# A fused attention and mixture-of-experts layer: x for the residual loaded earlier, score pieces apart from each other, casts in DRAM at other places

## The chip, the cores and the metric

The program runs on the 8 cores of one Trainium2 chip, each with its own sequence of the batch; the cores exchange nothing. The time is the device time of the slowest core in microseconds (us). Engines are called PE (TensorE, matrix products), ACT (ScalarE), DVE (VectorE), POOL (GpSimd) and SP (SyncE, which only issues DMAs here). SBUF is the on-chip memory, PSUM the memory into which PE writes.

## What is computed

One layer on x of shape (8, 2048, 1024), cut to what matters:

```python
q, k, v = einsum(x, Wq), einsum(x, Wk), einsum(x, Wv)      # 16 heads of 64
p = softmax(causal(q k^T / 8))                             # over 2048 positions
x = layernorm(x + (p v) Wo)                                # the O-projection and first residual
e = argmax(softmax(x w_router)); g = max(softmax(...))     # one expert of 8 per token
x = layernorm(x + g * (relu(x w1[e]) w2[e]))               # 1024 -> 4096 -> 1024
```

## The kernel before

The kernel has two blocks, with a barrier of all engines between them.

**Block one, attention.** The 16 heads go in 8 pairs, c = 0 to 7. First come the projections of pair 0, of V and of pair 1 (the list ITEMS). Then one loop runs over 320 steps s, 40 for each pair (u = s mod 40), and every engine's code runs the same loop. In a step PE makes

- one or two score pieces of the next pair (`s_piece`, L408 and L413): products whose row maximum DVE takes (`s_max`, L569 and L572). There are 72 pieces per pair in 40 steps, and they use two PSUM buffers in turn, so that piece n waits until DVE has read piece n-2;
- the scores of this step, transposed (`softmax_scores`, L433), which ACT turns into the exponential (L548);
- the products with V for a step that lies 4 to 7 steps back (`with_v`, L449; the lag is the table AV_LAG), after POOL has cleared the part above the diagonal (L328, L333) where there is one;
- until pair 5, a part of a projection for the pair after the next (`proj`, L383).

The last pair, c = 7, has no pieces.

POOL also issues all DMAs that change the type. `cast_weights` (L248) copies half a chunk of an expert's weights from float32 in DRAM to bfloat16 in DRAM; there are 48 such casts (experts 2, 4 and 6), which the second block loads as they are. Four may be under way: cast i waits for the landing of cast i-4. POOL works in order, so whatever stands behind a waiting cast waits too, the diagonals among it. Four casts are issued ahead of the loop, and the others in the loop at u = 3, 9, 15, 21, 28 and 34. POOL reaches the cast of u = 28 or 34 as soon as the diagonals and the copies ahead of it are done; units of kind "F" (no diagonal) hold nothing. In pairs 6 and 7 POOL also loads Wo and the first three chunks of expert 0 (ring buffers 0, 1, 2). SP fills the rows of `xs` in DRAM with zeros (L367), once pair 1 is projected.

**Block two.** Its first part goes through 16 tiles of 128 tokens: O-projection on PE (L761, L764), x added by DVE (L974), layer norm (DVE L934 to L937, ACT L849 to L869), a cast to bfloat16 (DVE L979), transposes (L729, L750), router (L773), position in the expert's list, and a scatter of the row to `xs` by POOL (L685). The cast of tile i-1 stands on DVE behind the addition of tile i, and the transposes of tile i-1 stand on PE ahead of the O-projection of tile i+1. Eight buffers `x1t` hold x; the first is loaded by SP late in block one, seven by ACT at the start of block two (L856), and the others by ACT when the scatter of the tile eight back has landed (L878). POOL loads ring buffers 3, 4 and 5 at the start of block two (L668) and buffer 6 behind the scatters. The second part goes through the 8 experts (up L796, down L813), with the weights through the ring of seven buffers.

## Time and profile before

| | us |
|---|---|
| median of the 3 runs shown (1583.67 to 1600.01) | 1584.11 |
| the profiled execution, device time | 1580.42 |
| its span on the slowest core (core 1; the cores lie between 1560.7 and 1579.1) | 1579.1 |
| first exponential of pair 0 to first exponential of pair 6 (core 1) | 150.9 to 584.1 |
| pair 6, pair 7 up to the end of DVE's work | 584.1 to 651.1, 651.1 to 711.4 |
| the tiles of block two: first and last addition of x | 727.8, 854.3 |
| first product of an expert, end | 901.9, 1579.1 |
| PE busy over the span | 1344.6 (85%) |
| ACT, DVE, POOL busy | 659.8, 611.5, 261.6 |

The profile is of one execution. A row of waits says who stood still and whose work ended the wait; a row of the timeline has the start, the duration, what ran and, in brackets, the idle time ahead of it. A matmul's duration in the trace is longer than the distance at which the next one can start, since they are pipelined. The clock in a row is the share of full speed that was granted to PE.

### The profile page before, as it was taken

The numbers are of one execution on the slowest core, as the hardware profiler recorded it, in microseconds if no ns is written. First come the engines' busy times: TensorE is split into PE (matmuls) and PEld (weight loads), VectorE is DVE, ScalarE is ACT, GpSimd is POOL, SyncE is SP. The second block draws the span as 40 slices with busy tenths as digits, with TensorE's granted clock in tenths as the row PEclk, the third lists the DMA queues.
The fourth block names the chain that finished last, engine by engine and source line by source line (L and its number), as shares of the span: only waits on it lengthen the run. The fifth ranks groups of instructions, "written<-read, shape, count | busy, mean of one in ns | idle before, by whom it ended". The sixth has DMA issues, their size and how long they took to land.

```text
span 1579.1 us, 23354 instructions; the slowest of 8 cores (1560.7 to 1579.1 us)
## 1 busy us (share of the span) xinstructions
PE 1344.6 (85%) x7504; PEld 680.6 (43%) x7504; DVE 611.5 (39%) x1176; ACT 659.8 (42%) x1034; POOL 261.6 (17%) x583
## 2 busy tenths in 40 slices
PE   4799888898889887775675299999999999999995
PEld 1334444444444443322232164646464655555552
DVE  6345767666666777403466100203030303030211
ACT  1123777777777777772233040504031313222220
POOL 4103333323333331100011000001010101000100
PEclk9999999999999999987888599999999999999997
DMA  9922999998787779998974889999999999999950
GB/s 151 129 31 59 177 168 119 113 111 105 90 102 91 90 94 142 139 129 151 185 123 108 200 133 168 204 291 294 168 190 278 318 171 179 252 335 164 168 116 28
DMA packets 31336, 247.22 MB, mean 157 GB/s; under 512 B 4712, under 2 KB 4840, under 8 KB 15088
## 3 DMA queue, kind: packets, MB, share of 16 engines
q0 software_dynamic: 20688, 163.66, 68.0%
q1 hardware_dynamic: 5040, 61.52, 12.9%
q10 hardware_dynamic: 5488, 20.50, 5.5%
q8 instruction: 68, 1.11, 0.3%
q14 instruction: 52, 0.43, 0.1%
HBM read 365.17 MB, written 81.86 MB: 283 GB/s over the span
## 4 chain that ended last, share of the span: by engine, by line
PE 31%; another core or an unknown queue 8%; DMA 5%; DVE 4%; issue 3%; ACT 1%; ACTq 0%; DVEq 0%; POOL 0%; POOLq 0%
PE ps_all L813 16%; PE ps_all L796 11%; DMA arena<-x 3%; PE ps_all L764 3%; DVE arena L1024 1%; DMA arena<-xs 1%; PE ps_all L729 1%; DVE arena L934 1%; DMA xs<-arena 1%; DVE arena L935 1%; PE ps_all L806 1%; PE ps_all L761 0%; DVE arena L979 0%; ACT arena L891 0%
## 5 line engine op out<-in xcount | busy, mean ns | idle before, releaser
L569 DVE TENSOR_REDUCE arena<-ps_all 128x1 f32<-128x512 f32 (+1 forms) x512 | 328.1, 669 | 153.5 <-PE ps_all L408 107.3
L548 ACT ACTIVATE arena<-ps_all 128x1024 bf16<-128x1024 f32 x320 | 279.5, 893 | 129.2 <-PE ps_all L433 124.7
L813 PE MATMUL ps_all<-arena 128*128 128x512 bf16 x1536 | 332.9, 379 | 0.0
L905 ACT ACTIVATE arena<-ps_all,arena 128x320 bf16<-128x320 f32 x256 | 133.6, 526 | 436.2 <-PE ps_all L796 431.2
L796 PE MATMUL ps_all<-arena 128*128 128x320 bf16 x2048 | 285.8, 301 | 15.0 <-ACT arena L905 14.1
L796 PEld LDWEIGHTS ps_all<-arena 128*128 128x128 bf16 x2048 | 199.4, 98 | 101.3 <-issue 22.6
L408 PE MATMUL ps_all<-arena 128*128 128x512 bf16 (+3 forms) x640 | 193.4, 347 | 45.1 <-DVE arena L569 41.0
L813 PEld LDWEIGHTS ps_all<-arena 128*128 128x128 bf16 x1536 | 149.7, 98 | 182.7 <-issue 3.4
L433 PE MATMUL ps_all<-arena 128*128 128x512 bf16 (+3 forms) x640 | 172.4, 352 | 16.3 <-ACT arena L548 16.3
L383 PE MATMUL ps_all<-arena 128*128 128x512 bf16 x512 | 139.2, 386 | 33.3 <-DMA arena<-xt 20.9
L449 PE MATMUL ps_all<-arena 128*128 128x512 bf16 (+3 forms) x640 | 153.3, 356 | 0.2
L1024 DVE SCALAR_TENSOR_TENSOR arena<-ps_all,arena 128x1024 f32<-128x1024 f32 x24 | 30.7, 1281 | 273.5 <-PE ps_all L813 273.0
L408 PEld LDWEIGHTS ps_all<-arena 128*128 128x128 bf16 x640 | 60.1, 97 | 153.5 <-issue 123.6
L1015 DVE MEMSET arena<- 128x4 int32 x8 | 0.5, 62 | 248.2 <-DMA out<-arena 248.2
L383 PEld LDWEIGHTS ps_all<-arena 128*128 128x128 bf16 x512 | 48.4, 99 | 96.7 <-issue 49.6
L328 POOL TENSOR_SCALAR_AFFINE_SELECT arena<-arena 128x128 bf16<-128x128 bf16 x192 | 49.9, 290 | 235.8 <-ACT arena L548 235.8
L433 PEld LDWEIGHTS ps_all<-arena 128*128 128x128 bf16 x640 | 58.0, 98 | 63.7 <-issue 29.2
L729 PE MATMUL ps_all<-arena 128*128 128x128 bf16 x304 | 25.7, 235 | 69.5 <-DVE arena L979 35.4
L449 PEld LDWEIGHTS ps_all<-arena 128*128 128x128 bf16 x640 | 59.1, 99 | 50.7 <-issue 5.1
L675 POOL DMA_INDIRECT out<-arena x24 | 25.5, 1064 | 326.1 <-DVE arena L1029 325.1
L668 POOL DMA_DIRECT2D arena<-w x37 | 19.9, 538 | 348.2 <-PE ps_all L813 172.8
L764 PE MATMUL ps_all<-arena 128*128 128x512 bf16 x256 | 74.2, 442 | 0.0
(124 smaller groups left out, 1010.1 us busy)
## 6 DMA issues: line engine op xcount, KB each, us to landing
arena<-w POOLq DMA_DIRECT2D x40, 2048.0 KB, 27.7
wcb<-w POOLq DMA_DIRECT2D x48, 1024.0 KB, 22.8
arena<-wcb SPq DMA_DIRECT2D x24, 2048.0 KB, 24.5
xs<-arena SPq DMA_DIRECT2D x8, 1285.0 KB, 42.5
arena<-xs ACTq DMA_DIRECT2D x8, 1028.0 KB, 18.8
arena<-x ACTq DMA_DIRECT2D x15, 512.0 KB, 9.8
arena<-xs ACTq DMA_DIRECT2D x8, 514.0 KB, 22.3
arena<-wqk POOLq DMA_DIRECT2D x8, 512.0 KB, 15.0
```

The source lines that it names most:

```text
L328: ii = gp.affine_select(PT[s % NPT][:, at:at + 128], PT[s % NPT][:, at:at + 128], [[1, 128]], ALU.is_ge, 0.0, base=0, channel_multiplier=-1)
L383: ii = t.matmul(ps, Wqk[c % 2][:, m % 2, dc, :], XT[:, m // 2, dc, :], start=(dc == 0), stop=(dc == NDC - 1))
L408: ii = t.matmul(ps_s[n % 2][:, lo:lo + w], Qb(c, hh)[:, tq * 128:(tq + 1) * 128], Kb(c, hh)[:, p * 512:p * 512 + w], start=True, stop=(p < ...
L433: ii = t.matmul(ps_st[n % 2][:, lo:hi], Kb(c, h)[:, kt * 128:(kt + 1) * 128], Qb(c, h)[:, g * 512 + qlo:g * 512 + qhi], start=True, stop=True)
L449: ii = t.matmul(ps_av[:, qlo:qhi], VV[:, kt, c, 64 * h:64 * h + 128], PT[n % NPT][:, lo:hi], start=(kind == "D1" and i == 0), stop=(unit_l ...
L548: a.activation(PT[s % NPT][:, 0:w], ps_st[s % 2][:, 0:w], AF.Exp, bias=0.0, scale=1.0).then_inc(s_ex, 1)
L569: v.reduce_max(MX[gg % 2][:, j, 1 - h, p:p + 1], ps_s[n % 2][:, 0:w], AX.X).then_inc(s_sr, 1)
L764: ii = t.matmul(sl, ZT[:, c, i * 128:(i + 1) * 128], Wo_bf[:, c, half * 512:(half + 1) * 512], start=False, stop=(c == NHC - 1))
L796: ii = t.matmul(work_f32(w)[:, 0:CAP], ring8(n)[:, dc, (fc % 8) * 128:(fc % 8 + 1) * 128], XTe[:, dc, :], start=(dc == 0), stop=(dc == NDC ...
L813: ii = t.matmul(ps_y[q][:, half * 512:(half + 1) * 512], hT[:, fc, o:o + 128], ring8(n)[:, fc % 8, half * 512:(half + 1) * 512], start=Fal ...
L905: a.activation(hT[:, fc, :], work_f32(w)[:, 0:CAP], AF.Relu, bias=b1s[:, e, fc:fc + 1], scale=1.0).then_inc(s_wev, 1)
L1024: v.scalar_tensor_tensor(vb[q][:, :], ps_y[q], xr[:, q, 1024:1025], xr[:, q, 0:1024], ALU.mult, ALU.add).then_inc(s_yev, 1)
```

## The change

- **Pieces.** In the loop PE makes the first piece of a step, then the step's scores, then the second piece.
- **Casts.** The first four wait for V's first product, four more follow V's 24th product, all ahead of the loop; in the loop there are seven per pair in place of six, at u = 3, 9, 15, 20, 25, 30 and 35, so that the 48th stands in pair 5 (before: pair 7).
- **x.** Each of the 16 tiles has a buffer entry and a semaphore of its own. Tiles 0 to 4 are loaded by SP once all scores of pair 5 are made, 5 to 10 by ACT at the start of block two, 11 to 15 by ACT, each behind the scatter that frees its place (0, 1, 5, 6, 7).
- **Ring.** Tiles 2 to 4 lie where ring buffer 1 is, so that chunk 1 is no longer loaded in pair 6 but between the scatters of tiles 8 and 9; chunk 3 waits for x of tile 6, and chunks 4 and 5 follow the scatters of tiles 1 and 4.

```diff
@@ POOL, block one
             load_wqk(2)
+            gp.wait_ge(s_vp, 1)
             for i in range(4):
+                cast_weights(i)
+            gp.wait_ge(s_vp, 24)
+            for i in range(4, 8):
                 cast_weights(i)
...
-            ncv = 4
+            ncv = 8
...
-                if u in (3, 9, 15, 21, 28, 34) and ncv < NCV:
+                if u in (3, 9, 15, 20, 25, 30, 35) and ncv < NCV:
                     cast_weights(ncv)
...
-                if c == 6 and u == 16:
-                    gp.wait_ge(s_st, 6 * NU)
-                    gp.dma_start(wring[1], w_h[0, 1]).then_inc(s_w[1], 16)
@@ SP, block one
             s.wait_ge(s_xz, 16 * EX)
-            s.wait_ge(s_st, 7 * NU)
-            s.dma_start(x1t[0][:, 0:1024], x_t[0]).then_inc(s_x[0], 16)
+            s.wait_ge(s_pj, 64)
+            s.wait_ge(s_st, 6 * NU)
+            for k in range(5):
+                s.dma_start(x1t[k][:, 0:1024], x_t[k]).then_inc(s_x[k], 16)
@@ PE, block one
-                if c + 1 < 8:
-                    for k in pieces_of(u):
-                        s_piece(NP * (c + 1) + k)
+                pieces = [NP * (c + 1) + k for k in pieces_of(u)] if c + 1 < 8 else []
+                if pieces:
+                    s_piece(pieces[0])
                 if c < 8:
                     softmax_scores(s)
+                if len(pieces) > 1:
+                    s_piece(pieces[1])
@@ POOL, block two
-            for n in range(3, 6):
-                load_w(n)
+            gp.wait_ge(s_x[6], 16)
+            load_w(3)
             for k in range(NTC):
...
+                if k == 1:
+                    load_w(4)
+                if k == 4:
+                    load_w(5)
+                if k == 8:
+                    for b in range(2, 5):
+                        gp.wait_ge(s_sc[b], 16)
+                    load_w(1)
             load_w(6)
@@ ACT, block two
-            for k in range(1, NXB):
+            for k in range(5, 11):
                 a.dma_start(x1t[k][:, 0:1024], x_t[k]).then_inc(s_x[k], 16)
...
                 k = i + 3
-                if NXB <= k < NTC:
-                    a.wait_ge(s_sc[k % NXB], 16 * (k // NXB))
-                    a.dma_start(x1t[k % NXB][:, 0:1024], x_t[k]).then_inc(s_x[k % NXB], 16)
+                if k in X_AFTER:
+                    a.wait_ge(s_sc[X_AFTER[k]], 16)
+                    a.dma_start(x1t[k][:, 0:1024], x_t[k]).then_inc(s_x[k], 16)
```

`X_AFTER` is {11: 0, 12: 1, 13: 5, 14: 6, 15: 7}. The other lines of the diff rename buffers and semaphores, and move `xb1` and `XT1` in SBUF.

How it moves instructions, at three places. On PE, two steps of the loop in a pair below 6 stood so (L383 projection, L408 and L413 pieces, L433 scores, L449 products with V):

```order
L383 MATMUL ps_all<-arena 128x512 x3
L408 MATMUL ps_all<-arena 128x384
L413 MATMUL ps_all<-arena 128x128
L408 MATMUL ps_all<-arena 128x512
L433 MATMUL ps_all<-arena 128x256
L449 MATMUL ps_all<-arena 128x512 x2
L383 MATMUL ps_all<-arena 128x512 x3
L408 MATMUL ps_all<-arena 128x512 x2
L433 MATMUL ps_all<-arena 128x512 x2
L449 MATMUL ps_all<-arena 128x512 x2
```

and now stand so (L389 is the projection, L414 and L419 the pieces, L439 the scores, L455 the products with V):

```order
L389 MATMUL ps_all<-arena 128x512 x3
L414 MATMUL ps_all<-arena 128x384
L419 MATMUL ps_all<-arena 128x128
L439 MATMUL ps_all<-arena 128x256
L414 MATMUL ps_all<-arena 128x512
L455 MATMUL ps_all<-arena 128x512 x2
L389 MATMUL ps_all<-arena 128x512 x3
L414 MATMUL ps_all<-arena 128x512
L439 MATMUL ps_all<-arena 128x512 x2
L414 MATMUL ps_all<-arena 128x512
```

The second piece of each step has moved behind the scores; nothing else on PE has changed its place.

On POOL, from the diagonal of u = 24 to that of u = 32 of a pair, there stood (L328 and L333 diagonals, L263 to L272 copies for a later pair, L248 a cast):

```order
L328 AFFINE_SELECT arena<-arena 128x128 x3
L263 COPY arena<-arena 64x512
L266 COPY arena<-arena 64x512
L333 AFFINE_SELECT arena<-arena 128x128
L268 COPY arena<-arena 64x512
L271 MEMSET arena 1x512
L272 MEMSET arena 1x512
L248 DMA wcb<-w 128x4096
L328 AFFINE_SELECT arena<-arena 128x128 x3
```

and now stand (L335 and L340 diagonals, L251 a cast):

```order
L335 AFFINE_SELECT arena<-arena 128x128 x3
L266 COPY arena<-arena 64x512
L269 COPY arena<-arena 64x512
L340 AFFINE_SELECT arena<-arena 128x128
L251 DMA wcb<-w 128x4096
L271 COPY arena<-arena 64x512
L274 MEMSET arena 1x512
L275 MEMSET arena 1x512
L251 DMA wcb<-w 128x4096
L335 AFFINE_SELECT arena<-arena 128x128 x3
```

Two casts (of u = 25 and u = 30) stand where there was one (of u = 28), and the diagonal of u = 32 stands right behind the second.

On POOL at the start of block two there stood three chunks ahead of all scatters (L668 a chunk of weights, L685 a scatter; the last row has the first of the experts' chunks too):

```order
L668 DMA arena<-w 128x8192 x3
L685 DMA xs<-arena 16896x1028 x16
L668 DMA arena<-w 128x8192 x10
```

and now there stand (L676 a chunk, L693 a scatter):

```order
L676 DMA arena<-w 128x8192
L693 DMA xs<-arena 16896x1028 x2
L676 DMA arena<-w 128x8192
L693 DMA xs<-arena 16896x1028 x3
L676 DMA arena<-w 128x8192
L693 DMA xs<-arena 16896x1028 x4
L676 DMA arena<-w 128x8192
L693 DMA xs<-arena 16896x1028 x7
L676 DMA arena<-w 128x8192 x10
```

Two of the three chunks have moved in among the scatters, and one more, chunk 1, stands there now.

## Rows read from the trace of the kernel before

**Rows 1.** Cores view: span and mean granted clock of core 5.

```profile
core 5: 1574.2 us, clock 0.958
```

**Rows 2.** Stretches: PE, PEld, DVE, ACT, POOL busy (x instructions), clock, DMA share, GB/s.

```profile
439.50:511.80 72.30, 64.71 (x354) 30.52 (x353) 50.43 (x85) 53.61 (x72) 23.49 (x60) 1.00 0.81 96
...
584.10:651.10 67.00, 52.51 (x286) 24.11 (x283) 50.22 (x84) 48.81 (x64) 13.55 (x43) 1.00 1.00 139
651.10:711.40 60.30, 41.48 (x167) 15.95 (x165) 6.20 (x9) 46.25 (x61) 9.91 (x35) 0.86 1.01 134
...
771.30:811.00 39.70, 29.21 (x153) 12.51 (x153) 22.37 (x80) 11.51 (x24) 3.80 (x4) 0.75 0.94 144
811.00:854.30 43.30, 33.20 (x208) 14.59 (x207) 26.49 (x111) 17.26 (x36) 5.70 (x6) 0.92 0.60 123
...
901.90:1579.10 677.20, 639.79 (x3800) 363.09 (x3800) 99.61 (x164) 159.98 (x325) 43.18 (x57) 0.98 0.90 202
```

**Rows 3.** Waits of PE in pair 4 (439.5 to 511.8): total, times, longest.

```profile
PE ps_all L408 <- DVE arena L569: 4.7, 14, 0.6
```

**Rows 4.** Waits of PE in pair 6 (584.1 to 651.1).

```profile
PE ps_all L408 <- DVE arena L569: 13.5, 25, 1.8
```

**Rows 5.** Timeline of PE, two pieces of one step of pair 4.

```profile
495.82 0.38 PE L408 MATMUL ps_all<-arena 128*128 128x512 bf16 x1
496.42 0.38 PE L408 MATMUL ps_all<-arena 128*128 128x512 bf16 x1 [0.22 <-DVE arena L569]
```

**Rows 6.** Line 248 at 204 us: one cast, its issue and its landing.

```profile
L248 POOL DMA_DIRECT2D wcb<-w x1: 523/523/523, 204.3 to 204.3; - x1
...
DMA to landing us min/median/max: 40.6/40.6/40.6
```

**Rows 7.** Line 248 between 242 and 350 us: the casts issued.

```profile
L248 POOL DMA_DIRECT2D wcb<-w x10: 523/526/534, 242.2 to 348.8; - x10
```

**Rows 8.** Landing of the first of these ten, issued at 242.2.

```profile
DMA to landing us min/median/max: 32.7/32.7/32.7
```

**Rows 9.** Landing of the last of these ten, issued at 348.8.

```profile
DMA to landing us min/median/max: 15.1/15.1/15.1
```

**Rows 10.** Line 248 in pair 4 (439.5 to 511.8).

```profile
L248 POOL DMA_DIRECT2D wcb<-w x6: 523/526/534, 448.5 to 505.4; - x6
...
DMA to landing us min/median/max: 11.6/11.7/13.5
```

**Rows 11.** The barrier between the blocks: POOL's and DVE's drain, start at the end.

```profile
L241 POOLq DRAIN  x1: 21479/21479/21479, 698.7 to 698.7; - x1
...
L241 DVEq DRAIN  x1: 705/705/705, 710.7 to 710.7; - x1
```

**Rows 12.** Line 248 at 667 us: the last cast, its issue and its landing.

```profile
L248 POOL DMA_DIRECT2D wcb<-w x1: 534/534/534, 667.9 to 667.9; - x1
...
DMA to landing us min/median/max: 49.4/49.4/49.4
```

**Rows 13.** Line 974, the additions of x on core 1, and their wait for x.

```profile
L974 DVE TENSOR_TENSOR arena<-ps_all,arena x16: 1224/1225/1226, 727.8 to 854.3; 128x1024 f32<-128x1024 f32 x16
...
  DMA arena<-x: 11.4, 2
```

**Rows 14.** Line 974 on core 5.

```profile
L974 DVE TENSOR_TENSOR arena<-ps_all,arena x16: 1223/1224/1226, 727.7 to 847.7; 128x1024 f32<-128x1024 f32 x16
```

**Rows 15.** Line 589 on core 5, attention's last work on DVE.

```profile
L589 DVE TENSOR_TENSOR arena<-ps_all,arena x64: 681/689/696, 163.1 to 713.4; 64x512 bf16<-64x512 f32 x64
```

**Rows 16.** Chain that ended last: casts (L979) of three successive tiles, start and duration.

```profile
809.30 0.69 DVE arena L979
...
818.08 0.69 DVE arena L979
...
825.24 0.69 DVE arena L979
```

**Rows 17.** Line 685, the scatters of rows to xs.

```profile
DMA to landing us min/median/max: 7.0/8.2/24.5
```

33 lines of the change are left out of this document (17 added, 16 removed).

## The prediction

> **What bounds the kernel now.** I read the cores first, then stretches cut at the stages, then PE's waits inside a stage, then the landings of single DMAs, and last the chain that ended last.
>
> In the experts PE works 639.8 of 677.2 us [rows 2]; the change leaves that stage as it is, and its start only moves. In a pair below 6 no engine is full: of 72.3 us PE is busy 64.7, ACT 53.6, DVE 50.4 [rows 2]. PE is the nearest, and its largest wait is for DVE's maxima: 14 times, 4.7 us [rows 3]. The timeline shows which piece waits: the second of a step starts 0.60 us after the first, of which the trace calls 0.22 idle [rows 5]. Pieces without a wait start 0.22 apart (0.60 less 0.38, the recorded duration that the pipeline hides), so a wait recorded as 0.22 costs 0.38. I therefore add 0.16 to each recorded wait. Pair 6 has fewer products and more waits, 25 and 13.5 us [rows 4].
>
> Between the blocks nobody works for 9 us. DVE's drain ends at 711.4, POOL's begins at 698.7 and lasts 21.5 us, to 720.2 [rows 11]. The last cast, issued at 667.9, lands 49.4 us later, at 717.3 [rows 12]; the drain ends 2.9 us behind it. I read this as POOL's drain waiting for its own DMAs.
>
> In the tiles of block two the first and the last addition are 126.5 us apart, 11.4 of them spent waiting for x [rows 13]. Behind that wait the tiles also go slowly: the casts of successive tiles are 8.8 us apart, then 7.2 [rows 16], and the slow stretch has a mean granted clock of 0.75, the next one 0.92 [rows 2] (a mix of the 1.2 and 2.4 GHz levels).
>
> **The change, part by part.**
>
> *Pieces.* The second piece now stands behind the scores, so DVE has its previous maximum done sooner relative to PE. All of the wait would be 4.7 + 14 x 0.16 = 6.9 us per pair; nothing if PE then stands for ACT at the same steps. ACT's 53.6 and DVE's 50.4 us fit into 66, so I take 5 us per pair. For pair 6 the whole would be 13.5 + 25 x 0.16 = 17.5 us, but pair 7, without any piece, still takes 60.3 us against 67.0 [rows 2], so the gain is 0 to 7; I take 6. Pair 7 stays.
>
> *Casts, the price.* One more per pair, and a cast that waits holds POOL, so the question is what a cast costs the DMA engines when they are queued. Ten were issued from 242.2 to 348.8 [rows 7]; the first landed at 274.9 [rows 8], the last at 363.9 [rows 9]. In 89.0 us landed nine casts and one load of Wqk, which is half as large: 89.0 / 9.5 = 9.37 us a cast, 4.7 a Wqk. The bounds are 8.9 (Wqk counted like a cast) and 11.7, what a cast alone takes from issue to landing [rows 10], its latency included. I take 9.37, since a queue hides the latency.
>
> The Trainium skill's HBM Reference, Specifications (TRN2), gives each core some 358 GB/s of memory bandwidth. A cast reads 2.1 MB and writes 1.05, so by that page my estimate is 8.8 us a cast, and the first rival below would come true. The trace's longer 9.37 is what the sum uses.
>
> *Casts, the schedule.* The four new ones ahead of the loop lie where the DMA engines have little to do, and I cost them at nothing; if they lasted into the zero fills they would add at most four times 9.37 to the queue. In the loop seven casts and a Wqk want 7.5 x 9.37 = 70.3 us of DMA per pair. That fits into today's 72.3 but not into 67.3, the pair less 5 us. So POOL will wait, and behind it the diagonals. The tightest place is u = 30: right behind that cast stands the diagonal of u = 32, which PE needs at step 37. In pair 4 that cast is the loop's 34th and waits for the 30th. The loop's fifth, issued at 204.3, lands at 244.9 today [rows 6], with the zero fills around it, and would again. 25 casts and 4 Wqk later is 244.9 + 27 x 9.37 = 497.9; with 1.5 us for the issue and the diagonal it is 499.4. Today PE is at step 37 of pair 4 at 439.5 + 37/40 x 72.3 = 506.4 [rows 2]. The casts thus allow 7.0 us of gain by then, though PE alone could have had some 24 (4.9 pairs x 5). Behind that place only five casts remain, and none at u = 30: PE gains at its own rate, 43 steps x 5/40 = 5.4. Attention gains 7.0 + 5.4 + 6 = 18.4 us. With nothing for the pieces it is 0, with all of them and no hold 6 x 6.9 + 7 = 48.
>
> *The barrier.* POOL's last DMA is now chunk 2, issued in pair 7 at u = 4, some 50 us ahead of the end; the casts are done in pair 5. On core 1 the 8.8 us go. On core 5 the last product ends at 713.4 + 0.7 = 714.1 [rows 15] and the first addition starts at 727.7 [rows 14]: 13.6 us. On core 1 it is 7.6 us from the drain's end to the first addition (727.8 less 720.2), which stays; core 5 gains 6.0. If the drain waited for something else, 0.
>
> *x in the tiles.* Tiles 0 to 4 are there long before; 5 to 10 are issued at once, with one chunk behind them where today there are three. The 11.4 us of waits go. At 7.16 us a tile [rows 16], 15 distances are 107.4 us; with two or three tiles in the low clock where the pipeline fills, 112. Core 1 gains 14.5, core 5, with 120.0 today [rows 14], 8.0. A new wait: ACT issues x of tile 13 at tile 10 behind scatter 5, and behind ACT's wait stand the norm of tile 11 and all that follows. Scatter 5 is issued two tiles earlier, 14 us, and a scatter lands after 8.2 us in the median, 24.5 at worst, in a queue with chunks [rows 17]; chunk 5 is just ahead of it. The price is 0 to 10 us; I take 0, because ACT stands idle for the next tile's statistics anyhow. The later chunk 1 has five tiles and the way to the first expert, over 80 us, and costs nothing; were it late, an expert would wait a chunk's landing.
>
> PE stands idle for some 2 us at each tile (33.2 busy of 43.3 us, and 29.2 of 39.7), and here the trace can be read two ways: at 811 to 854 us the tiles keep 7.2 us and a mean clock of 0.92, at 771 to 811 they go at 8.8 and 0.75 [rows 2, 16]. The Trainium skill's TensorE: Matmul & The Clock Gate, section on psum-queue depth-cycling, says that short, frequent idling between groups of products is enough to make the clock swing, without any long wait. By that rule taking x's wait away would not bring the clock back; this is the third rival, which would cost 20 us of the sum. The later stretch speaks against the rule, the earlier one for it.
>
> *The sum.* The slowest core decides. Core 1: 18.4 + 8.8 + 14.5 = 41.7, to 1537.4. Core 5, 1574.2 us today [rows 1]: 18.4 + 6.0 + 8.0 = 32.4, to 1541.8. So core 5 or one like it becomes the slowest. The profiled execution was 1.3 us over its span and 3.7 us under the median of the runs shown: 1541.8 + 1.3 + 3.7 = 1546.8. I give 1546.
>
> **The rivals.**
>
> *The casts don't hold.* For it: at 8.9 us a cast, the low bound, 27 x 0.47 = 13 us more are allowed, and a diagonal's lag can hide a late cast. Against it: 9.37 is measured over ten. Attention then gains 6 x 5 + 6 = 36, that is 17.6 more: 1529. Chance 0.18.
>
> *The pieces bring nothing.* For it: ACT is busy for 53.6 of 72.3 us, with latencies between, so that PE may meet it next. Against it: the waits recorded are for DVE. Attention gains 0: 1565. Chance 0.12.
>
> *The clock stays low in the tiles.* For it and against it stand the two stretches above. 15 distances of 8.78 us [rows 16] make 131.7 in place of 112: 1566. Chance 0.11.
>
> *POOL is held far longer.* If a queued cast cost 11.7 us like a lone one [rows 10], the 34th would come 27 x 2.33 = 63 us later; PE would be 56 us late at that step in place of 7 early. Less the other gains of 5.4 + 6 + 14 us, core 5 ends 30 us later than today: 1610, slower. It decides from 10.6 us a cast (27 x 1.2 = 7 + 25.4). Against it: nine landings in a row at 9.37. Chance 0.05.
>
> **Chances and range.** The forecast has 0.50, within some 12 us; the remaining 0.04 is for what I don't see, such as a late scatter. A measurement tells this kernel from another by about 1%, 16 us: faster means under 1568, slower over 1600. Faster: 0.50 + 0.18 and 0.14 of the 0.23 of the second and third rival, which end 2 to 3 us under that bound, 0.82; slower 0.05; the rest, 0.13, within 1%. The range goes from 1520 to 1568: it takes in most of the first rival and half or more of the second and third, and leaves out 0.2.
>
> **What would show it.** Right: POOL's casts wait for casts, tens of us in all; PE waits for POOL's diagonal near step 37 of pairs 1 to 4, some 3 us each; pairs 1 to 4 take about 70 us, 5 about 67, 6 about 61; the drain ends with DVE; no addition waits for x; tiles are 7.2 us apart and the clock is above 0.9. Wrong: pairs at 67 without a wait for diagonals (first rival), pairs at 72 (second), tiles at 8.8 (third), pairs over 75 (fourth), or ACT standing at tile 10 for scatter 5.

## The result, and the profile after

The changed kernel takes 1578.18 us (median of 19 runs), the kernel before 1586.37 us on the same chip (19 runs): a ratio of 0.9945, with an interval from 0.9925 to 0.9964, or 8.7 us. Medians are over all runs; the ratios and their intervals leave out the runs in which the cores of one die ran longer at a lower clock. Forecast were 1546, between 1520 and 1568. The change is a gain that can be measured, but it lies within 1%, and the forecast missed by 32 us.

The span of the profiled execution is 1577.0 us on core 5, which the prediction had expected to become the slowest (cores: 1558.2 to 1577.0). Stretches of it, with the columns of [rows 2] (stretch, its length, busy PE, PEld, DVE, ACT and POOL, clock, DMA share, GB/s): pair 4, pair 6, pair 7, all tiles, a piece of the tiles, the experts:

```profile
432.80:503.20 70.40, 63.28 (x354) 30.82 (x353) 51.68 (x85) 53.78 (x72) 24.01 (x60) 1.00 0.99 112
572.90:635.30 62.40, 50.78 (x286) 24.05 (x285) 51.40 (x84) 48.66 (x65) 9.89 (x36) 1.00 0.80 138
635.30:693.30 58.00, 40.72 (x165) 15.90 (x163) 5.57 (x9) 45.07 (x58) 8.88 (x33) 0.85 0.19 37
702.80:853.10 150.30, 88.08 (x519) 38.40 (x518) 69.40 (x253) 42.97 (x86) 13.93 (x16) 0.83 0.83 129
756.00:783.00 27.00, 18.27 (x108) 8.05 (x108) 14.58 (x58) 8.65 (x18) 3.46 (x4) 0.87 1.15 70
898.50:1577.00 678.50, 641.64 (x3800) 364.13 (x3800) 99.63 (x164) 160.54 (x325) 43.18 (x57) 0.98 0.90 202
```

The pairs became shorter, as forecast. The DMA share of pair 7 fell from 1.01 [rows 2] to 0.19, and between 756 and 783 us it is 1.15 while only 70 GB/s are moved. The barrier (POOL's drain, DVE's drain, attention's last work on DVE; [rows 11, 15] before):

```profile
L244 POOLq DRAIN  x1: 6353/6353/6353, 683.5 to 683.5; - x1
L244 DVEq DRAIN  x1: 707/707/707, 695.6 to 695.6; - x1
L597 DVE TENSOR_TENSOR arena<-ps_all,arena x64: 675/688/695, 161.4 to 695.6; 64x512 bf16<-64x512 f32 x64
```

POOL's drain lasts 6.4 us instead of 21.5 (core 1, [rows 11]) and is over at 689.9, before DVE's. Then the additions of x (L990, before L974, [rows 14]), with what ended DVE's idle time ahead of them:

```profile
L990 DVE TENSOR_TENSOR arena<-ps_all,arena x16: 1224/1225/1225, 702.8 to 853.1; 128x1024 f32<-128x1024 f32 x16
...
  PE ps_all L780: 33.0, 12
  DMA arena<-x: 32.9, 2
```

Core 5 stage by stage, in us; the first column is the trace of before, the second the forecast:

| | before | forecast | measured |
|---|---|---|---|
| end of attention's last product | 714.1 | 695.7 | 696.3 |
| from there to the first addition | 13.6 | 7.6 | 6.5 |
| first to last addition | 120.0 | 112 | 150.3 |
| last addition to the first product of an expert | 49.6 | 49.6 | 45.4 |
| experts | 676.9 | 676.9 | 678.5 |

One line carries the miss: the tiles take 38.3 us more than forecast. Two additions stand 20.9 and 23.5 us behind the one before, 10 to 11 and 12 to 13; on the other cores too there are two such steps of 13.7 to 24.8 us. The waits of core 5 between 702 and 860 us (who waits, for whom, us, times, longest):

```profile
DVE arena L990 <- DMA arena<-x: 32.9, 2, 17.5
ACT arena L865 <- DMA xs<-arena: 26.0, 2, 20.9
```

ACT, ahead of the next step of the norm (L865), waits for a scatter, and DVE for a late tile of x. The scatters (L693) issued from 720 to 750 us and from 750 to 800 us:

```profile
L693 POOL DMA_INDIRECT xs<-arena x3: 977/987/1048, 728.7 to 742.9; - x3
...
DMA to landing us min/median/max: 5.2/7.4/9.6
```

```profile
L693 POOL DMA_INDIRECT xs<-arena x5: 946/952/979, 752.0 to 785.8; - x5
...
DMA to landing us min/median/max: 27.7/35.9/42.9
```

Scatter 5, issued at 765.9 behind chunk 5 (759.7), lands at 808.8: 42.9 us. At once ACT issues x of tile 13 (808.9), which lands at 835.6. The additions of tiles 11 and 13, and the load of x of tile 11:

```profile
802.29 1.22 DVE L990 TENSOR_TENSOR arena<-ps_all,arena 128x1024 f32<-128x1024 f32 x1 [15.37 <-DMA arena<-x]
835.69 1.22 DVE L990 TENSOR_TENSOR arena<-ps_all,arena 128x1024 f32<-128x1024 f32 x1 [17.51 <-DMA arena<-x]
```

```profile
L894 ACTq DMA_DIRECT2D arena<-x x1: 334/334/334, 767.3 to 767.3; - x1
...
DMA to landing us min/median/max: 34.9/34.9/34.9
```

So only the second long step hangs on scatter 5. Tile 11 has the place that scatter 0 had freed at 733.9; its load waited for no late scatter and was itself slow, 34.9 us, beside chunk 5 and the scatters.

### The profile page after: what moved, and what is told of

The parts are those of the page before. It is cut to its first block, busy times and chain, and to the rows that moved or that the text cites. A ratio compares the mean times of both kernels' runs of the same rounds, so it can differ in the third digit from the quotient of the medians.

```text
span 1577.0 us, 23368 instructions; the slowest of 8 cores (1558.2 to 1577.0 us)
## 1 busy us (share of the span) xinstructions
PE 1334.2 (85%) x7504; PEld 683.5 (43%) x7504; DVE 620.2 (39%) x1179; ACT 661.5 (42%) x1034; POOL 261.8 (17%) x583
## 4 chain that ended last, share of the span: by engine, by line
PE 40%; DMA 6%; DVE 4%; issue 3%; ACT 2%; ACTq 0%; DVEq 0%; POOL 0%; POOLq 0%
PE ps_all L829 21%; PE ps_all L812 14%; DMA xs<-arena 3%; PE ps_all L780 3%; DMA arena<-x 2%; DVE arena L1040 1%; DMA arena<-xs 1%; DVE arena L950 1%; PE ps_all L745 1%; PE ps_all L822 1%; DVE arena L951 1%; ACT arena L907 1%; PE ps_all L777 0%; DVE arena L995 0%; ACT arena L865 0%
## 5 line engine op out<-in xcount | busy, mean ns | idle before, releaser
L577 DVE TENSOR_REDUCE arena<-ps_all 128x1 f32<-128x512 f32 (+1 forms) x512 | 334.9, 672 | 140.6 <-PE ps_all L414 102.8
L829 PE MATMUL ps_all<-arena 128*128 128x512 bf16 x1536 | 336.2, 382 | 0.0
L812 PE MATMUL ps_all<-arena 128*128 128x320 bf16 x2048 | 284.3, 300 | 14.4 <-ACT arena L921 13.6
L414 PE MATMUL ps_all<-arena 128*128 128x512 bf16 (+3 forms) x640 | 210.0, 347 | 31.2 <-DVE arena L577 28.5
L439 PE MATMUL ps_all<-arena 128*128 128x512 bf16 (+3 forms) x640 | 172.9, 353 | 17.5 <-ACT arena L556 17.4
L389 PE MATMUL ps_all<-arena 128*128 128x512 bf16 x512 | 140.3, 389 | 37.1 <-DMA arena<-xt 19.8
L455 PE MATMUL ps_all<-arena 128*128 128x512 bf16 (+3 forms) x640 | 152.9, 355 | 3.9 <-POOL arena L340 3.7
L1040 DVE SCALAR_TENSOR_TENSOR arena<-ps_all,arena 128x1024 f32<-128x1024 f32 x24 | 30.7, 1281 | 281.9 <-PE ps_all L829 281.5
L414 PEld LDWEIGHTS ps_all<-arena 128*128 128x128 bf16 x640 | 60.6, 97 | 122.3 <-issue 86.1
L439 PEld LDWEIGHTS ps_all<-arena 128*128 128x128 bf16 x640 | 58.5, 98 | 75.1 <-issue 30.5
L389 PEld LDWEIGHTS ps_all<-arena 128*128 128x128 bf16 x512 | 48.6, 100 | 95.7 <-issue 52.3
L455 PEld LDWEIGHTS ps_all<-arena 128*128 128x128 bf16 x640 | 58.4, 100 | 53.2 <-issue 10.6
L865 ACT ACTIVATE arena<-arena 128x1 f32<-128x1 f32 x40 | 11.8, 295 | 160.2 <-DVE arena L953 134.2
L676 POOL DMA_DIRECT2D arena<-w x38 | 20.6, 541 | 346.2 <-PE ps_all L829 174.2
L335 POOL TENSOR_SCALAR_AFFINE_SELECT arena<-arena 128x128 bf16<-128x128 bf16 x192 | 50.0, 292 | 141.9 <-ACT arena L556 141.0
```

Source lines behind the costliest of these rows:

```text
L335: ii = gp.affine_select(PT[s % NPT][:, at:at + 128], PT[s % NPT][:, at:at + 128], [[1, 128]], ALU.is_ge, 0.0, base=0, channel_multiplier=-1)
L389: ii = t.matmul(ps, Wqk[c % 2][:, m % 2, dc, :], XT[:, m // 2, dc, :], start=(dc == 0), stop=(dc == NDC - 1))
L414: ii = t.matmul(ps_s[n % 2][:, lo:lo + w], Qb(c, hh)[:, tq * 128:(tq + 1) * 128], Kb(c, hh)[:, p * 512:p * 512 + w], start=True, stop=(p < ...
L439: ii = t.matmul(ps_st[n % 2][:, lo:hi], Kb(c, h)[:, kt * 128:(kt + 1) * 128], Qb(c, h)[:, g * 512 + qlo:g * 512 + qhi], start=True, stop=True)
L455: ii = t.matmul(ps_av[:, qlo:qhi], VV[:, kt, c, 64 * h:64 * h + 128], PT[n % NPT][:, lo:hi], start=(kind == "D1" and i == 0), stop=(unit_l ...
L577: v.reduce_max(MX[gg % 2][:, j, 1 - h, p:p + 1], ps_s[n % 2][:, 0:w], AX.X).then_inc(s_sr, 1)
```

## Experiments

The theory (1): the two chunks among the scatters make scatter 5 late, it holds ACT at tile 10, and ACT holds all that follows. The rivals: scatters are slow beside each other and the loads of x in any case (2), the tiles are slowed by something else (3), or by the casts' pacing (4). A fifth came after the first runs: the bytes queued in the DMA engines ahead of the first expert's rows set the end of block two (5).

Times are medians, with the ratio to the kernel before on the same chip and its interval. Medians from different sets of runs are compared by their ratios.

**1. One part at a time.** First the part on x alone (pieces and casts as before the change), and the changed kernel without it.

```diff
@@ x_only, against the changed kernel
-            ncv = 8
+            ncv = 4
...
-                if pieces:
-                    s_piece(pieces[0])
+                if c + 1 < 8:
+                    for k in pieces_of(u):
+                        s_piece(NP * (c + 1) + k)
@@ undo_x, against the changed kernel
-    X_AFTER = {11: 0, 12: 1, 13: 5, 14: 6, 15: 7}
...
-            gp.wait_ge(s_x[6], 16)
-            load_w(3)
+            for n in range(3, 6):
+                load_w(n)
```

> The kernel before with only the part of the change that concerns x: the tiles' own places, the loads of x and the chunks among the scatters; score pieces and casts as before. By theory 1 or 2 the late scatters come from this part alone: attention as before (last product near 714 on core 5), first to last addition 140 to 150 us instead of 120.0, time 1606 to 1616, slower by some 20 to 30 us. Theory 4 (the collapse of the transfers comes from the casts' new pacing or from the earlier end of attention): first to last 112 to 118, time 1575 to 1582.

> The changed kernel with its pieces and its casts (eight early, seven in a pair), but x, its places and the chunks as before the change. If the part on x is what the forecast had wrong in sign: first addition as in the changed kernel (698 to 705 us), first to last addition 115 to 135 us, first expert 165 to 183 us after the first addition instead of 196, time 1560 to 1570, that is 8 to 18 us under the changed kernel's 1578. If the part on x is neutral and the loss lies in the casts' hold (pair 1), the time is the changed kernel's, 1575 to 1582.

x_only: 1599.76 us, ratio 1.0076 (1.0052 to 1.01), slower by 12 us, where 20 to 30 were expected. On its slowest core, core 2, the additions go from 722.4 to 871.8, 149.4 us, with 30.7 us of waiting for x, and scatter 5 takes 42.2 us to land. undo_x, with the eight places of x, chunk 1 in pair 6 and chunks 3 to 5 ahead of the scatters: 1562.96 us, 0.9854 (0.98 to 0.9908), so that the part on x costs some 14 us in the changed kernel too, by the ratios (0.9945 less 0.9854). On core 5 its first to last addition takes 122.1 us and its first expert starts 172.9 us after the first addition, in place of 195.7. The part on x has the wrong sign; the late scatters come from it and not from the casts' pacing or the earlier end of attention. With the 8 us forecast as its gain that is 22 of the 32 us. The rest is spread: the kernel before took 2.3 us more in these runs, and in undo_x the way from the first addition to the first expert and the experts take some 3 us each more on core 5 than before.

Then the other two parts alone, and the changed kernel with one cast less in a pair.

```diff
@@ pieces_only, against the kernel before
+                if pieces:
+                    s_piece(pieces[0])
                 if c < 8:
                     softmax_scores(s)
+                if len(pieces) > 1:
+                    s_piece(pieces[1])
@@ casts_only, against the kernel before
+            gp.wait_ge(s_vp, 24)
+            for i in range(4, 8):
+                cast_weights(i)
...
-                if u in (3, 9, 15, 21, 28, 34) and ncv < NCV:
+                if u in (3, 9, 15, 20, 25, 30, 35) and ncv < NCV:
@@ six_casts, against the changed kernel
-                if u in (3, 9, 15, 20, 25, 30, 35) and ncv < NCV:
+                if u in (3, 9, 15, 21, 28, 34) and ncv < NCV:
```

> The kernel before with only the new places of the score pieces. By the runs so far the pieces give 2.6 us a pair (69.6 for 72.2) and 5 to 6 in pair 6, and six casts in a pair do not hold TensorE: pairs 1 to 5 at 69.6 to 70 us, none of them longer, last product 18 to 20 us earlier than in the kernel before. Block two can't start that much earlier if GpSimd's drain waits for the last casts and chunks: first addition 8 to 18 us earlier, time 1568 to 1578. By the prediction's schedule (the casts hold TensorE) the pairs would be held at about 70 us in pair 4 and end at the same 18 us; by a price of 5 us a pair without hold they would be 67.

> The kernel before with only the new beginning and pacing of the casts. If the hold lies where the runs so far show it (pair 1, behind the zero fills and the eight early casts), pair 1 is up to 6 us longer on most cores and pairs 2 to 5 stay at 72.2 us; by the prediction's schedule no pair is longer than today, since seven casts and a Wqk (70.3 us) fit into 72.3. The casts are done a pair earlier, so GpSimd's drain ends with VectorE's, which gives 6 to 9 us at the barrier, or 0 if the drain waits for the chunks instead. Time 1575 to 1587.

> The changed kernel with one edit: six casts in the loop of a pair instead of seven. Pair 1 at 69.6 us instead of 72 to 79, the other pairs unchanged, last product 2 to 9 us earlier. If the end of block two is set by its own transfers, which all begin with the barrier, the whole gain arrives: time 1569 to 1575. If the late scatter's wait takes it up, 1576 to 1580.

pieces_only: 1566.61 us, 0.9891 (0.986 to 0.9923), which is better than the whole change. casts_only: 1580.3, 0.9984 (0.9955 to 1.0014), no difference that can be measured. six_casts: 1570.23, 0.9918 (0.9891 to 0.9946), as expected, though the interval overlaps the changed kernel's. By their ratios the three parts give 17, 2.5 and -12 us, together some 8: they add up to the change's 8.7.

Pair 4 of pieces_only on core 5, PE's largest wait in it, and POOL's drain:

```profile
431.20:500.80 69.60, 63.09 (x354) 30.84 (x352) 51.67 (x85) 53.79 (x72) 23.42 (x59) 1.00 0.57 99
```

```profile
PE ps_all L408 <- DVE arena L571: 3.0, 7, 0.7
```

```profile
L241 POOLq DRAIN  x1: 23209/23209/23209, 679.8 to 679.8; - x1
```

The pieces take 2.7 us off a pair, since PE still waits for DVE 7 times instead of 14 [rows 3]. Without the new casts POOL's drain ends at 703.0 and the first addition is at 709.5, 18.6 us behind the last product. In casts_only this is 6.6 us, so the barrier's gain is the casts', as forecast. On every core of pieces_only and of the kernel before POOL's drain ends 2.9 us after its last cast has landed; on every core of casts_only and of the changed kernel, where POOL's DMAs have landed long before, it takes 6.4 us. All eight cores of six_casts and pieces_only have pair 1 at 69.6 or 69.7 us; with seven casts it takes 72.0 to 79.1 in the changed kernel and 72.7 to 82.1 in undo_x. In casts_only, where PE is later anyhow, only cores 4 and 6 show the hold (78.2 and 74.7). The later pairs are the same with six and with seven to within some 1 us (core 5 of the changed kernel: 70.8, 70.0, 70.4 for 69.7, 70.0, 69.6).

The pieces and the early casts together, six in a pair, without the part on x:

```diff
@@ no_x, against undo_x
-                if u in (3, 9, 15, 20, 25, 30, 35) and ncv < NCV:
+                if u in (3, 9, 15, 21, 28, 34) and ncv < NCV:
```

> The kernel before with the new places of the pieces and the eight early casts, but six casts in the loop of a pair and x as before the change. Pieces alone gave 17.7 us, casts alone 4, x alone took 14. If the parts add up and the early casts help only at the barrier: last product near 690 us, first addition 5 to 7 us behind it instead of 18 as with the pieces alone, first expert 165 to 170 us after the first addition, time 1545 to 1556. If the chunks' transfers in block two can't start earlier (their places come free with attention, but the DMA engines are then busy with casts), the first addition is earlier and the first expert is not: time 1560 to 1567.

1570.88 us, 0.98 (0.9739 to 0.986), in a set of runs in which the kernel before takes 1600.49. The first addition is 6.6 us behind the last product on core 5, as expected; but the tiles take 134.3 us there, with four waits for x (26.2 us). By its ratio the run lies where adding parts would put it (0.98 of some 1584 us is 1552). Whether the earlier start is paid for in the tiles, where x is loaded beside chunks 3 to 5, is not shown: undo_x starts them only 3.2 us later (700.4 for 697.2) and takes 122.1 us, where the kernel before takes 1588.48. One kernel, eight_places and eight_again below, differs by 5.5 us in the tiles between these two sets of runs.

**2. The scatters' waits taken away.** chunks_behind puts chunks 4 and 5 behind all scatters; x_ahead gives each tile of x a place that waits for nothing, tiles 11 to 15 in ring buffers 4 and 5, with chunks 4 and 5 loaded once these tiles are scattered.

```diff
@@ chunks_behind, against the changed kernel
-                if k == 1:
-                    load_w(4)
-                if k == 4:
-                    load_w(5)
...
+            load_w(4)
+            load_w(5)
             load_w(6)
@@ x_ahead, against the changed kernel
-            for k in range(5, 11):
+            for k in range(5, NTC):
                 a.dma_start(x1t[k][:, 0:1024], x_t[k]).then_inc(s_x[k], 16)
...
-                k = i + 3
-                if k in X_AFTER:
-                    a.wait_ge(s_sc[X_AFTER[k]], 16)
-                    a.dma_start(x1t[k][:, 0:1024], x_t[k]).then_inc(s_x[k], 16)
```

> The changed kernel with one edit: GpSimd issues chunks 4 and 5 behind all sixteen scatters instead of behind scatters 1 and 4; the loads of x keep their waits for scatters 0, 1, 5, 6 and 7. Theory 1 (the two chunks, queued among the scatters, hold scatter 5 and so ScalarE): scatters 3 to 7 land in 7 to 12 us instead of 31 to 43, no addition is more than 10 us behind the one before, first to last addition 110 to 118 us on core 5 instead of 150.3, and the time falls by 32 to 40 us, to about 1542. Theory 2 (scatters are slow beside each other and beside the loads of x, whatever else is queued): they still take 25 us or more, the two long distances stay near 20 us, first to last 140 to 150, time 1568 to 1578. A middle outcome (one long distance left, 125 to 135 us) would say that the loads of x are part of the cause.

> The changed kernel without any wait of a load of x for a scatter: ScalarE loads tiles 5 to 15 at the start of block two, tiles 11 and 12 in the place of ring buffer 4, tiles 13 to 15 in that of ring buffer 5; chunks 4 and 5 are loaded behind the scatters of the tiles that lie there. Theories 1 and 2 (a late scatter holds ScalarE, and it holds the tile's chain): nobody waits for a scatter, first to last addition 110 to 118 us, time near 1540. Theory 3 (the tiles are slowed by something else in that stretch, the low clock or GpSimd's own steps, and the late loads are only beside it): first to last 130 us or more, time 1558 or more. If the time saved in the tiles comes back as a wait of the first experts for chunk 4 or 5, the last addition is 35 us earlier but the time is not.

The tiles behaved nearly as theory 1 had it, and the times, expected near 1542 and 1540, did not. In chunks_behind the scatters land in 5.3 to 19.8 us on core 0, and no addition there is more than 10.2 us behind the last; on three other cores one step of 11.7 to 15.0 us is left. The scatters ahead of chunk 1 land in 4.6 to 10.1 us on all cores, so scatters beside each other and beside loads of x are not slow (rival 2 falls). The time is 1581.26 us, 0.9971 (0.9953 to 0.9989). x_ahead takes 1578.68, 0.9945 (0.9921 to 0.9969), the same as the changed kernel; its first and last addition are 110.4 to 122.6 us apart on all cores, so rival 3 falls too. On its slowest core, core 1, the additions and the first load of an expert's weights into PE:

```profile
L987 DVE TENSOR_TENSOR arena<-ps_all,arena x16: 1224/1225/1225, 699.9 to 819.4; 128x1024 f32<-128x1024 f32 x16
...
  PE ps_all L781: 41.9, 15
```

```profile
L813 PEld LDWEIGHTS ps_all<-arena x2048: 95/98/147, 893.9 to 1515.3; 128*128 128x128 bf16 x187
```

No addition waits for x any more and the last one comes at 819.4; the first expert starts 74.5 us later, in place of 47.3 on this core of the changed kernel (all cores: 67.8 to 74.9, in place of 43.9 to 49.5). Some 27 us went from the one wait into the next. So the waits in the tiles were real, but both kernels take them away by putting chunks 4 to 6 behind the scatters, beside the first expert's rows, and that costs as much.

**3. What sets it.** x_ahead_six is x_ahead with six casts in a pair; rows_first is that with chunks 4, 5 and 6 behind the rows of the first expert.

```diff
@@ x_ahead_six, against x_ahead
-                if u in (3, 9, 15, 20, 25, 30, 35) and ncv < NCV:
+                if u in (3, 9, 15, 21, 28, 34) and ncv < NCV:
@@ rows_first, against x_ahead_six
+            gp.wait_ge(s_xr[0], 32)
+            for n in range(4, 7):
+                load_w(n)
```

> As the kernel with all of x loaded ahead, and besides with six casts in the loop of a pair instead of seven (the eight ahead of the loop stay). The prediction's schedule says that seven casts and a Wqk hold GpSimd, and through its diagonals TensorE, to about 70.0 us a pair. If that is so, pairs 1 to 5 fall to 66 to 68 us (6.5 x 9.37 = 60.9 us of transfers no longer hold), attention is 8 to 18 us shorter and the time 8 to 18 us under that of the kernel with x ahead alone, near 1525 to 1532. If the pieces' gain ends at another wait (ScalarE or VectorE) instead, the pairs stay at 69 to 70 us and the time is the same within 3 us, or up to 5 us longer where the last casts reach into GpSimd's drain.

> As the kernel with all of x loaded ahead and six casts, and besides GpSimd issues chunks 4, 5 and 6 only when the rows of the first expert have landed. There, on core 5, the rows landed 38.7 us after their issue, beside these three chunks, and the first expert started 80.3 us after the last addition. Theory 5 (the end of block two is set by the bytes queued in the DMA engines ahead of the first expert's rows, so that a faster row of tiles only waits longer there): rows land in 8 to 14 us, the first expert starts 50 to 57 us after the last addition, time 24 to 32 us less than 1572, near 1544; the experts stay at 677 to 685 us if the chunks are still in time. Rival (the rows are slow by themselves, 128 partitions of scattered lines): still 30 us or more, time 1565 or more. If the late chunks are paid for in the experts, these are longer by what was saved.

x_ahead_six: 1572.13 us, 0.992 (0.9896 to 0.9943). Its pairs are at 69.6 as the second case had it, with only pair 1 shorter; by the ratios it is some 4 us under x_ahead, which the intervals don't separate. Its scatters on core 5 ahead of chunk 1 (issued at 785.7) and from there on, then the loads of the first three experts' rows (L895):

```profile
L692 POOL DMA_INDIRECT xs<-arena x9: 946/950/1051, 724.3 to 784.8; - x9
...
DMA to landing us min/median/max: 4.3/5.5/7.0
```

```profile
L692 POOL DMA_INDIRECT xs<-arena x8: 950/950/977, 784.8 to 823.4; - x8
...
DMA to landing us min/median/max: 7.0/19.9/21.4
```

```profile
L895 ACTq DMA_DIRECT2D arena<-xs x3: 390/585/708, 844.9 to 847.3; - x3
...
DMA to landing us min/median/max: 30.8/40.2/43.2
```

On this core one chunk among the scatters makes every later one some 15 us late, up to the end. That is no rule: on cores 1, 2, 3, 6 and 7 of this run the scatters come back to 5 to 9 us within five, and so they do on core 5 of x_ahead, whose code is the same here. There they take 19.9, 14.9, 12.6, 7.0, 6.3, 8.0 and 9.9 us:

```profile
L692 POOL DMA_INDIRECT xs<-arena x7: 950/950/977, 785.0 to 818.2; - x7
...
DMA to landing us min/median/max: 6.3/9.9/19.9
```

The rows of the first expert then stand beside three chunks. rows_first takes those away; the same loads (L895), PE's largest wait in the first experts, and the first expert in x_ahead_six (L813) and in rows_first (L811):

```profile
DMA to landing us min/median/max: 8.2/12.3/42.7
```

```profile
PE ps_all L828 <- DMA arena<-w: 22.5, 4, 7.9
```

```profile
L813 PE MATMUL ps_all<-arena x2048: 296/299/471, 889.2 to 1507.5; 128*128 128x320 bf16 x187
```

```profile
L811 PE MATMUL ps_all<-arena x2048: 296/299/471, 853.2 to 1500.5; 128*128 128x320 bf16 x187
```

The first expert starts at 853.2 in place of 889.2, 36.0 us earlier, as much as three chunks take: where they stand in a queue they land 12.4 us apart (x_by_sync, 895.0 to 944.4 us, four distances). On all eight cores it starts 31.5 to 43.4 us after the last addition, in place of 71.6 to 82.0. But the experts take 709.6 us in place of 680.3, since PE now waits for chunks. The time is 1566.59, 0.9896 (0.9852 to 0.9939), some 4 us better than x_ahead_six by the ratios instead of the 24 to 32 expected. Theory 5 holds for the start of the experts; what I had taken for hidden, the late chunks, was not. In these two kernels the first experts wait for transfers, first for the rows, then for the chunks.

**4. The same work in another order.** x_by_sync: SP issues the late tiles of x, chunk 1 is loaded in pair 6 again, chunks 3 and 4 go ahead of the scatters and 5 and 6 behind the first rows. eight_places: besides, the eight places of the kernel before, so that chunk 5 can follow scatter 7. In x_by_sync tiles 2 to 4 also lie where ring buffer 5 is, no longer buffer 1, and ACT loads them at the start of block two. These are several edits at once, and none is priced alone.

```diff
@@ x_by_sync, against six_casts
+                if c == 6 and u == 16:
+                    gp.wait_ge(s_st, 6 * NU)
+                    gp.dma_start(wring[1], w_h[0, 1]).then_inc(s_w[1], 16)
...
             load_w(3)
+            load_w(4)
...
+            gp.wait_ge(s_xr[0], 32)
+            for n in range(5, 7):
+                load_w(n)
...
+            for k in X_AFTER:
+                s.wait_ge(s_sc[X_AFTER[k]], 16)
+                s.dma_start(x1t[k][:, 0:1024], x_t[k]).then_inc(s_x[k], 16)
@@ eight_places, against x_by_sync
-    X_AFTER = {11: 0, 12: 1, 13: 2, 14: 3, 15: 4}
+    X_AFTER = {k: k - 8 for k in range(8, 16)}
...
+                if k == 7:
+                    load_w(5)
```

> The change of x built the other way, with six casts and the new places of the pieces: SyncE, which has nothing else to do, issues the loads of x of tiles 11 to 15 and waits for scatters 0 to 4, so that no engine of the tiles stands behind a scatter; chunk 1 is loaded in attention as before the change; chunks 3 and 4 go ahead of the scatters, chunks 5 and 6 behind the first expert's rows, so that no chunk stands among the scatters. If theories 1 and 5 are both right: scatters 5 and later land in 4 to 7 us, first to last addition 108 to 114 us, the first expert starts 32 to 45 us after the last addition, time 1515 to 1535. If the tiles or the rows are slow without chunks beside them: distances of 9 us or more, or rows of 25 us, time 1550 or more. If the loop of the experts needs the head start of the ring, it becomes longer than 685 us.

> As the kernel in which SyncE loads the late tiles of x, but with the eight places of x of the kernel before: tile k goes into the place of tile k-8 behind its scatter. That frees the place of chunk 5, which is issued behind scatter 7; only chunk 6 is left behind the first expert's rows. Theory 5: the DMA engines were nearly idle (share 0.15 to 0.20 from 780 to 820 us on core 5) while two chunks waited for the experts to start, and the experts then waited 12.4 us for chunks. So: tiles 108 to 120 us, the first expert starts within 5 us of that kernel's (852 on core 5), experts 678 to 686 us instead of 696, time 1536 to 1546. Rival: chunk 5 among the scatters slows them as before, additions wait for x of tiles 14 and 15, first expert 10 us later or more, time 1550 or more.

> The kernel with the eight places of x and SyncE's loads once more, beside the two others on one chip and against the kernel before in five rounds: its ratio was 0.972 where the kernel before took 1600 us. Expected 0.970 to 0.980; 0.985 or more would say that much of the first ratio belonged to that chip.

x_by_sync: 1553.92 us, 0.9812 (0.9739 to 0.9884), above the 1515 to 1535 expected. The tiles take 110.4 to 117.0 us and the first expert starts 31.8 to 39.5 us behind them, nearly as expected, but the experts take 693 to 698 us. The DMA engines of core 5 while only scatters go and while chunks go (columns as above), and PE's largest wait in the first experts:

```profile
780.00:820.00 40.00, 26.85 (x186) 12.44 (x184) 24.61 (x97) 14.84 (x31) 5.08 (x6) 0.93 0.17 68
860.00:900.00 40.00, 39.36 (x277) 25.75 (x275) 0.00 (x0) 16.59 (x30) 2.11 (x4) 1.00 1.01 178
```

```profile
PE ps_all L832 <- DMA arena<-w: 12.4, 2, 10.7
```

They are little used in the first (0.17), and 12.4 us are missing later: one chunk. eight_places puts it there. Where the kernel before takes 1600.49 it takes 1554.41, 0.9721 (0.9678 to 0.9765), which would be 1541 beside a kernel before of 1585, within the 1536 to 1546 expected. But what its rival foresaw is there too: on core 5 an addition waits 10.5 us for x, and the first expert starts at 861.4, 9.7 us later than in x_by_sync. As eight_again, the same kernel beside undo_x and six_casts, it takes 1537.97 us, 0.9691 (0.9654 to 0.9728), just under the range expected. Core 5 of eight_again, additions and the experts' first load of weights:

```profile
L989 DVE TENSOR_TENSOR arena<-ps_all,arena x16: 1223/1224/1226, 695.8 to 812.9; 128x1024 f32<-128x1024 f32 x16
...
  DMA arena<-x: 6.5, 1
```

```profile
L815 PEld LDWEIGHTS ps_all<-arena x2048: 95/98/147, 851.4 to 1467.2; 128*128 128x128 bf16 x187
```

This version beats both kernels, by some 49 us that before; by the ratios undo_x and six_casts are 26 and 36 us above it. Core 5 in four of these kernels, us:

| | last product to first expert | experts | chunks ahead of or beside the first rows |
|---|---|---|---|
| x_ahead_six | 197.3 | 680.3 | 3, 1, 4, 5, 6 |
| rows_first | 161.4 | 709.6 | 3, 1 |
| x_by_sync | 161.4 | 696.5 | 3, 4 |
| eight_again | 162.2 | 678.0 | 3, 4, 5 |

Core 5 isn't the slowest of eight_again: cores 0 and 1 take 14 us more. On core 0 the way from the last product to the first expert is 172.4 us long, and the three scatters behind chunk 5 take 27.0 to 30.0 us, in place of 16.3 to 20.1 on core 5. Why is open.

**5. In one queue or on the same engines?** chunk1_by_sync is x_ahead_six with the second chunk loaded by SP, from weights that are cast already, so that it reads half the bytes and the first expert multiplies by other weights.

```diff
-                if k == 8:
-                    for b in range(2, 5):
-                        gp.wait_ge(s_sc[b], 16)
-                    load_w(1)
...
+            for b in (2, 3, 4, 7):
+                s.wait_ge(s_sc[b], 16)
+            s.dma_start(wring[1], wcb_h[0, 1]).then_inc(s_w1, 16)
```

> As the kernel with all of x loaded ahead and six casts, but SyncE loads the second chunk (half the bytes read, from the tensor of weights that are cast already, so the first expert multiplies by other weights) at the time at which GpSimd loaded it there. On core 5 scatters 8 and earlier landed in 4 to 7 us, and those behind the chunk in 16 to 21 us. If they were late because they stood behind the chunk in GpSimd's queue, they now land in 4 to 9 us and the last one lands 12 to 16 us earlier. If the 16 DMA engines are what they share, the scatter beside the chunk still takes over 10 us, and those behind it come back to 5 us within two tiles, since the chunk is over in 7 us. If scatters are slow beside any load for as long as it lasts, up to the end of the stage, they stay at 16 us or more.

The chunk goes from 784.2 to 796.7 us on core 5 (12.5, where 7 were expected), scatter 8 beside it takes 14.0 us, and the next four 9.6, 7.4, 8.0 and 5.6. Behind a chunk in POOL's queue the first five took 20.9, 20.8, 19.6, 15.7 and 19.1 in x_ahead_six, and 19.9, 14.9, 12.6, 7.0 and 6.3 in x_ahead. The last two again take 14.7 and 19.6 us, beside chunk 4, which is issued behind them. So both seem to count: the place in the queue, for the first three scatters at least, and the engines that all queues share. This is one execution of each. The Trainium skill's DMA: Bandwidth & Descriptors, section SWDGE vs HWDGE vs iDMA, says that each DMA engine goes round between its queues; scatter and chunk side by side, 14.0 and 12.5 us, agree with that. The execution took 1595.31 us, where the kernel before takes 1600.49; on core 5 the first expert still starts 79.0 us behind the last addition, beside chunks 4 to 6.

What stays open is why the mixture in the changed kernel moves so little, 70 GB/s at a full DMA share, with scatters of up to 42.9 us. Scatters and loads of x without a chunk don't do it (chunks_behind), and a chunk with scatters but no loads of x holds them some 20 us (x_ahead); no run took the three apart further.

## Why the prediction was wrong

- *Attention*: 17.8 us gained, 18.4 forecast. The sum came right by luck, from terms that did not. **Pieces**: 2.7 us a pair for 5; the formula for a wait held (14 waits of 4.7 us are 6.9, the 7 left of 3.0 are 4.1, the difference is 2.8), but half the waits stayed. That two pieces without a wait start 0.22 us apart does not follow from 0.60 less 0.38, which is the recorded idle time, but the trace of before shows it (422.14 to 422.36). **Schedule**: the price of a cast held (the loop's fifth lands at 243.9 for 244.9 forecast, the 30th at 495.4 for 497.9, so 9.31 us a cast), and POOL waits for casts as forecast (155.0 us from 220 to 700 us, 33 times). But with 2.7 us a pair PE hardly comes up with the casts; the hold comes in pair 1, 2 to 9 us by core, where the casts land 12.8 to 14.7 us apart until the last zero fill has landed (244.5), and costs about 1 us at most in pairs 2 and 4. Behind the 34th cast six remain, not five, and nothing hangs on it. Pair 5 takes 69.7, not 67. Pair 6 takes 62.4, which on core 5 (69.0 before) is the 6 us forecast.
- *The first rival*, that casts don't hold, would have been right for pairs 2 to 5, but its 1529 rested on 5 us a pair. The second (pieces bring nothing) and the fourth (POOL held far longer) fell. The third (the clock) is small: where no transfer is late, core 5 of x_ahead_six goes from first to last addition in 110.4 us, at a mean clock of 0.95.
- *Barrier*: right, in place and size (7.1 us on core 5 for 6.0); POOL's drain does wait for its own DMAs (2.9 us past the last landing on every core).
- *x in the tiles* is the step that failed, four times over. **The waits for x**: "the 11.4 us of waits go"; DVE waits 32.9 us, in two waits. The first is for tile 11, whose load took 34.9 us; the forecast had no term for a slow load of x. **The new wait** at tile 10 was named, "The price is 0 to 10 us; I take 0"; it is 20.9 us long and makes the load of tile 13 late. With both the tiles take 38.3 us more than the 112 forecast. The bound was the worst scatter of before [rows 17], 24.5 us against 14 of lead; the scatter took 42.9. Those scatters had all chunks issued ahead of the first of them; this one had a chunk issued 6 us ahead of it and two loads of x beside it, and I took the one landing for the other. **Chunk 1** "costs nothing": it takes some 12.4 us of the engines among the scatters, while they are little used in pair 7 (share 0.19); no run moves it alone. **The sum** took the 49.6 us from the last addition to the first expert as fixed, and the tiles' distances as the only thing ahead of them. Experiment 2 shows that they are not: with no wait for x left, the way to the first expert grows to 67.8 to 74.9 us and the time is the same. A rival in which the transfers queued ahead of the first expert's rows bind was missing (rows_first shows it). In the trace of before their DMA share was 0.94 and 0.60 with the tiles still running [rows 2], and I read those columns for the clock alone.

## What to carry to other kernels

A wait that a tile pipeline shows may be one of several doors of the same room: before taking it away, list the transfers that must land between two points, when each can be issued, and what stands ahead of it in a queue, at the pace at which transfers land there. Here three chunks that became free only with the last tiles cost 36 us ahead of the first expert's rows. Moving a load out of a stretch in which the DMA engines idle can cost what it takes, and an early start buys only what the transfers allow. An engine on the critical path should not wait for a place to load into; an idle one (SP here) can.

## What the hardware showed that I had not expected

- A scatter of 128 rows lands after 5.5 us when nothing else is queued (4.3 to 7.0, x_ahead_six, core 5), some 20 us right behind one chunk, and up to 42.9 us behind a chunk and earlier scatters and beside two loads of x (the changed kernel).
- Behind a chunk the scatters can stay late: x_ahead_six issues them up to 7 us apart, and on core 5 the last one, issued 38 us after the chunk, still takes 21.4 us. On other cores they recover within five scatters.
- POOL's drain ends 2.9 us after POOL's last DMA has landed, on all cores of the kernel before and of pieces_only; where all had landed before, it takes 6.4 us (casts_only, the changed kernel).
- The DMA share says how long packets are under way, not what is moved: 1.15 with 70 GB/s between 756 and 783 us in the changed kernel, 1.01 with 178 GB/s where almost only chunks are loaded (x_by_sync, 860 to 900 us; a chunk counts there with the 2 MB that it writes).
